# Halving the down weights of a fused decoder layer in four pieces in place of one

## The edit

The stage `w_down.0` becomes four, `w_down.0.0` to `w_down.0.3`, each of 512 columns. The first stands where the one stood, the second behind `c_xn.1`, the third behind `c_kv.1`, the fourth behind `c_xt.1`. The readers wait for four signals.

```diff
+DN_PARTS = 4
+DN_CH = (N_W2 - O_DN) // DN_PARTS
...
-    c_p.0.1.0 c_p.0.1.1 c_r.0.1 c_p.0.2.0 w_down.0 c_rb.0.0 c_xn.1 c_kv.1 c_p.0.2.1 c_kb.1.0 c_p.0.3.0 c_p.0.3.1
-    c_ns.2.0 c_o.0.0 c_ol.0.0 c_ns.2.1 c_ol.0.1 c_xt.1 c_rb.0.1 c_oh.0.0 c_oh.0.1 c_o.0.1 c_q.1.0 c_ng.1 c_w.0
+    c_p.0.1.0 c_p.0.1.1 c_r.0.1 c_p.0.2.0 w_down.0.0 c_rb.0.0 c_xn.1 w_down.0.1 c_kv.1 w_down.0.2 c_p.0.2.1 c_kb.1.0 c_p.0.3.0 c_p.0.3.1
+    c_ns.2.0 c_o.0.0 c_ol.0.0 c_ns.2.1 c_ol.0.1 c_xt.1 w_down.0.3 c_rb.0.1 c_oh.0.0 c_oh.0.1 c_o.0.1 c_q.1.0 c_ng.1 c_w.0
...
 # GpSimd
-                    pool.wait_ge(down_hi, 1)
-                    nc.gpsimd.tensor_tensor(dn["l"], dn_raw, dn["h"].bitcast(F), ALU.subtract).then_inc(down_split, 1)
+                    n, = a
+                    here = slice(n * DN_CH, (n + 1) * DN_CH)
+                    pool.wait_ge(down_hi, n + 1)
+                    nc.gpsimd.tensor_tensor(dn["l"][:, here], dn_raw[:, here], dn["h"][:, here].bitcast(F), ALU.subtract)\
+                        .then_inc(down_split, 1)
...
 # ScalarE
+                    n, = a
+                    here = slice(n * DN_CH, (n + 1) * DN_CH)
                     act.wait_ge(down_in, 16)
-                    nc.scalar.activation(dn["h"], dn_raw, ACT.Copy).then_inc(down_hi, 1)
+                    nc.scalar.activation(dn["h"][:, here], dn_raw[:, here], ACT.Copy).then_inc(down_hi, 1)
...
 # VectorE before its first gated product, TensorE before its first down matmul
-                        dve.wait_ge(down_split, 1)
+                        dve.wait_ge(down_split, DN_PARTS)
...
-                        pe.wait_ge(down_split, 1)
+                        pe.wait_ge(down_split, DN_PARTS)
```

## The computation

```python
x = x + _L0_attn_ref(_layernorm(x), Wq, Wk, Wv, Wo, Wvg, bvg, Wog, bog, Wqi, Wki, Wwi, bi)
x = x + _L0_xattn_ref(_layernorm(x), ctx_1024, ctx_1024, fside_BxSxS2_0, mask_BxSxS2_ik1, ...)
x = x + _L0_ffn_ref(_layernorm(x), gate_weight, e_score_correction_bias, gate_proj, up_proj, down_proj)

# _L0_ffn_ref
for e in range(E):                        # E = 8 experts, H = 256, I = 128
    combine_w = jnp.where(topk_idx == e, topk_weight, 0.0).sum(-1)
    g = xf @ gate_proj[e].T
    u = xf @ up_proj[e].T
    o = jax.nn.silu(g) * u @ down_proj[e].T
    y = y + combine_w[:, None] * o
```

## Where the time went without the edit

| what | value |
|---|---|
| median of 3 runs | 409.72 us (408.87 to 410.02) |
| the profiled execution's own time | 410.33 us |
| its span, slowest core (core 3) | 408.5 us |
| spans of the 8 cores | 405.6 to 408.5 us |
| busy share of the span | PE 91%, DVE 85%, ACT 65%, POOL 52% |
| mean granted TensorE clock, core 3 | 0.962 |

### Profiler output for the unedited kernel

How to read it: one execution, slowest core, us unless ns; L and a number is a source line. 1 busy time by engine, 2 the same in 40 slices (tenths; PEclk the granted TensorE clock), 3 DMA queues, 4 the chain that set the end, 5 groups by cost and what they waited for, 6 DMA issues and landing times. The chain is left out here.

```text
span 408.5 us, 9957 instructions; the slowest of 8 cores (405.6 to 408.5 us)
## 1 busy us (share of the span) xinstructions
PE 372.6 (91%) x3040; PEld 319.8 (78%) x3040; DVE 346.7 (85%) x1429; ACT 266.7 (65%) x868; POOL 211.4 (52%) x351
## 2 busy tenths in 40 slices
PE   0769899999999999999999798668999999999897
PEld 0658787889987989878888468356989898898796
DVE  2599998999999998999989756767999998998593
ACT  2572699955887659875899986136848646774141
POOL 2269359862957735788695645532073226206013
PEclk9988999999999999999999988776999999999999
DMA  7940200010001100000201003020001001100000
GB/s 196 293 148 2 78 3 2 2 59 21 2 2 41 39 2 2 2 1 2 57 2 37 2 2 115 8 52 5 2 17 34 28 4 25 39 2 2 26 2 27
DMA packets 10400, 14.13 MB, mean 35 GB/s; under 512 B 5004, under 2 KB 7916, under 8 KB 10220
## 3 DMA queue, kind: packets, MB, share of 16 engines
q1 hardware_dynamic: 10348, 13.49, 11.5%
HBM read 11.70 MB, written 1.05 MB: 31 GB/s over the span
## 5 line engine op out<-in xcount | busy, mean ns | idle before, releaser
L454 POOL TENSOR_TENSOR s_sm<-s_sm,s_rinv 128x512 f32<-128x512 f32 x64 | 66.5, 1062 | 28.5 <-DVE s_rinv L901 28.4
L610 ACT ACTIVATE s_sm<-s_sm,s_nm 128x256 f32<-128x256 f32 x128 | 63.5, 505 | 2.0 <-DVE s_nm L892 1.8
L892 DVE CUSTOM_DVE_ANT_0 s_sm<-s_ps,s_mb 128x256 f32<-128x256 f32 x128 | 47.8, 417 | 7.5 <-PE s_ps L1111 3.9
L624 ACT ACTIVATE s_pt<-s_ps 128x512 f32<-128x512 f32 x64 | 36.3, 594 | 10.3 <-PE s_ps L1111 8.3
L1879 PE MATMUL x_ps<-x_x2th,wh 128*128 128x256 f32 (+1 forms) x136 | 40.4, 297 | 1.5 <-DVE x_x2tl L1614 1.5
L1111 PE MATMUL s_ps<-idn,s_sm 128*128 128x128 f32 x256 | 37.3, 278 | 2.1 <-POOL s_sm L454 2.1
L1506 ACT ACTIVATE w_raw<-w_raw,nmx 128x120 f32<-128x120 f32 x96 | 36.5, 383 | 3.6 <-DVE nmx L1735 3.6
L1879 PE MATMUL x_ps<-x_x2tl,wh 128*128 128x256 f32 (+1 forms) x136 | 38.5, 283 | 0.0
L1879 PE MATMUL x_ps<-x_x2th,wl 128*128 128x256 f32 (+1 forms) x136 | 38.5, 283 | 0.0
L1449 POOL TENSOR_TENSOR x_hrl<-x_hf,x_hrh 128x256 fp32r<-128x256 f32 x32 | 23.1, 743 | 26.1 <-ACT x_hrh L1562 26.0
L1111 PEld LDWEIGHTS s_ps<-idn,s_sm 128*128 128x128 f32 x256 | 28.3, 141 | 9.6 <-issue 4.6
(11 more groups left out here) (234 smaller groups left out, 1288.5 us busy)
## 6 DMA issues: line engine op xcount, KB each, us to landing
w_raw<-in_w SPq DMA_DIRECT2D x8, 385.0 KB, 4.9
s_pt<-in_w SPq DMA_DIRECT2D x3, 512.0 KB, 8.4
s_g1t<-in_w SPq DMA_DIRECT2D x2, 512.0 KB, 10.7
s_sm<-in_w SPq DMA_DIRECT2D x2, 512.0 KB, 12.1
w_raw<-in_w SPq DMA_DIRECT2D x1, 1024.0 KB, 5.0
x<-in_x SPq DMA_DIRECT2D x1, 768.0 KB, 13.3
kbd<-front_r SPq DMA_DIRECT2D x48, 15.0 KB, 1.8
out_dram<-x_ob SPq DMA_DIRECT2D x3, 256.0 KB, 2.2
```

What stands on the lines that cost most here:

```text
L454: nc.gpsimd.tensor_tensor(two, two, rinv[:, u % DEEP, 2 * j:2 * j + 2].unsqueeze(2) .broadcast_to([P, 2, L]), ALU.mult).then_inc(pr_ready[ ...
L610: ins = nc.scalar.activation(sm[:, u % DEEP, h, :], sm[:, u % DEEP, h, :], ACT.Exp, bias=nm[:, u % DEEP, h:h + 1], scale=-1.0, accum_out=r ...
L624: fb.drained(nc.scalar.activation(pt[:, u % 2, :, j * 2 * P:(j + 1) * 2 * P], fb.bank(s)[:, :].rearrange("p (k n) -> p k n", k=T), ACT.Cop ...
L892: ins = nc.vector.tensor_tensor_reduce(out=sm[:, u % DEEP, h, :], in0=fb.bank(s)[:, i * L:(i + 1) * L], in1=mb[:, t, :], scale=-SCALE, sca ...
```

## Measured

Change in run time: -0.71%.

| | before | after |
|---|---|---|
| median of 20 runs | 410.13 us | 407.25 us |
| ratio, 95% interval | | 0.9929, 0.9912 to 0.9946 |
| profiled execution, its own time | 410.33 us | 406.19 us |
| its span, slowest core | 408.5 us | 404.4 us |
| median span of its cores | 407.4 us | 402.5 us |

The kernel is 0.7% faster, 410.13 x 0.0071 = 2.9 us. First the head of the page after, slowest core (core 2), and behind it the busy line of before (core 3). The numbers of matmuls and of VectorE's instructions are the same, and only the splitting adds three instructions each on ScalarE and GpSimd. So the gain is not in less work: the same instructions take less time, TensorE's 4.2 us less and VectorE's 2.3 us less.

The account below looks back on a forecast made before the run. Around 257 us TensorE bounds the kernel, waiting in program order for VectorE, held by GpSimd. Net 3.0 us from the gap after costs plus 1.1 us from the clock gave 409.7 - 4.1 = 405.6 us, range 402.6 to 408.6.

Parts of the forecast that it names:

- The gap: TensorE before the output matmuls: with GpSimd in four pieces VectorE gets in, taking away nearly all of 3.35 us idle.
- The clock: TensorE from 260.5 to 267: clock may stay at 1.00, at most 2.7 us, four chances in ten, entered as 1.1.
- The costs: ScalarE and GpSimd: three fixed costs each, and the fourth piece ahead of the first output halves; 0.3 us, mostly slack.
- From core to kernel: Whole kernel: the summed gain of 4.1 us is taken in full off the kernel's 409.7 us, giving 405.6 us.
- The rival: GpSimd's three adjoining pieces hold VectorE 3.4 us; only 1.1 us back, 411.1 us; slower by over 0.3%: 0.05.

## Review

### Why the prediction held, and which of its steps were mis-sized

It said 405.6 us with a range of 402.6 to 408.6 and a chance of 0.83 for faster; measured were 407.25 us. The gain is 2.9 us, where it had summed 4.1. Another 0.4 us of the distance is its starting point, 409.7 us from three runs, where 20 runs gave 410.13.

**The main cause is that GpSimd's one 2048-column subtraction held up VectorE's normalisation for its whole length.** It stretched one instruction of 0.41 us to 4.6 to 4.8 us on every core, and cut into four it stretches it to 1.36 to 1.38. With GpSimd's part alone in four the kernel took 0.993 of the time before (0.9904 to 0.9956); with ScalarE's part alone in four, VectorE was still held for 4.6 us on every core, and the feed-forward input was normalised 26.0 us into the second block, as before. Leaving the instruction whole and only moving it away from the normalisation gave 0.9946 (0.9917 to 0.9975), and no normalising instruction was held. The rest of the gain is the clock, which the shorter wait kept up (below). The Trainium skill ("SBUF — State Buffer", section "Who interferes with whom") says that VectorE and GpSimd share a pair of SBUF ports, and that whoever issues first has it for the whole instruction while the other is blocked. On VectorE's side it names tensor-scalar operations in a 2-port mode, and, where the GpSimd instruction reads SBUF, operations with two SBUF inputs. The traces agree: the SBUF-to-SBUF `x_neg` went from 0.28 to 1.36 us under a GpSimd instruction, `front_r<-front_f,front_r` with both inputs in SBUF from 0.43 to 0.59, while operations with an input in PSUM kept their 0.41 us under a GpSimd instruction of 4.57 us.

The steps one by one. The sum was 1.2 us too high; somewhat under 0.5 us of it is the costs, 0.8 us the way from a core's gain to the kernel's:

- *The gap.* The prediction had the normalisation end 3.4 us earlier, the bank of keys and values free with it, and nearly all of TensorE's 3.35 us gone. The eviction of that bank starts 3.25 us earlier in the median core (10.31 to 7.06 us behind the border, the start of the second block), and TensorE's gap is down to 0.7 us or none. Right.
- *The clock.* It gave four chances in ten that the clock stays at 1.00, worth 2.7 us at most. It stayed up on all eight cores: before, every core ran at least one of the two groups of 16 output matmuls at the lower level of 1.2 GHz (1.48 to 1.94 us), after it none does (1.07 us). But it brought less than 2.7 us: filling the idle time with matmuls that nobody reads, with VectorE held as before, moved the median core by 1.1 us and the kernel by a ratio of 0.9954 (0.9929 to 0.9979). The 1.1 us entered in the sum came out right by luck: it was four tenths of 2.7 us, and what happened was the whole event at less than half its price.
- *The costs.* This is the term that was mis-sized. The prediction took 0.3 us, for fixed costs and a fourth piece ahead of the first output halves, mostly in slack. From the end of VectorE's low half of the activations (`xntl`) to the eviction of the output projection the median core took 2.6 us before and takes 3.4 after. The added time stands in two VectorE instructions that are now themselves held. The fourth piece is what brings them under GpSimd: with all four pieces side by side and none ahead of the output halves, GpSimd does its instruction `x_xb<-x,front_f` 0.6 us earlier, the two are not held, and the output projection is evicted at 15.0 us in place of 15.8. The timeline of VectorE and then of GpSimd, core 0 of the changed kernel:

```profile
263.42 0.69 DVE L1727 TENSOR_TENSOR front_r<-front_f,front_r 128x256 fp32r<-128x256 f32 x1 [2.09 <-ACT front_r L1505]
264.03 0.79 DVE L1704 TENSOR_SCALAR x_neg<-front_f 128x240 f32<-128x240 int32 x1
```

```profile
262.53 1.29 POOL L1446 TENSOR_TENSOR x_xb<-x,front_f 128x512 f32<-128x512 f32 x1
263.78 0.90 POOL L1414 TENSOR_TENSOR front_r<-front_f,front_r 128x240 fp32r<-128x240 f32 x1
```

Before, these two took 0.43 and 0.28 us, and with the low half left out they take 0.43 and 0.28 again. So the cost is 0.26 + 0.51 = 0.8 us in place of 0.3, and the sum up to the normalisation of the feed-forward input closes: 3.25 + 1.2 - 0.8 = 3.65 us, where the median core moved by 3.7, from 26.0 to 22.3 us behind the border. The 1.2 us is the clock's: from the eviction of keys and values to the end of `xntl` the median core took 6.5 us before and takes 5.3 us after, and 5.3 us too with the idle time filled and nothing else changed.
- *From core to kernel.* The prediction took what a core gains for what the kernel gains. A typical core gains 3.7 us from the border to its end, the kernel 2.9 us. The time is that of the slowest core, and that one gained less: over 7 executions before and 19 after, the median core's span went from 407.25 to 403.0 us, 4.25 us, and the slowest core's from 408.5 to 405.4 us, 3.1 us. In the profiled execution the slowest core of the changed kernel lies 1.9 us over the median: it reaches the border 1.1 us later, and its first logits start at 18.7 us against 16.7 to 16.8 on the other seven, behind key-block transfers whose issue took 6.32 us, against 5.22 us on core 0. Why those transfers took longer, and why the cores of the changed kernel lie further apart in general, wasn't tried and stays open.
- *The rival.* Adjoining pieces would hold VectorE as one instruction does, with 411.1 us. With four adjoining pieces the longest held instruction was 1.36 to 1.52 us on all eight cores; on one core both normalising instructions were held, 2.80 us together. It did not happen.

What is left is small: with GpSimd's subtraction all but left out the median core ends 0.9 us earlier than with the change. The two other orders of the pieces that were tried were worse in the median core, by 0.6 us with the key blocks put first and 1.6 us with all four pieces ahead of them; in the kernel's time neither can be told from the change (one time of 406.28 us and a median of 407.3 us, against 407.25).

### What to carry to other kernels

When one instruction of VectorE takes ten times its median once, look for what GpSimd did in the same stretch: a long GpSimd instruction that reads and writes SBUF can cost VectorE its whole length, though neither waits for a semaphore of the other. Cut it, or place it over VectorE operations that read PSUM, and then look again, as a shift of one engine against the other makes new meetings. And an idle stretch of TensorE may cost more than its length, since the matmuls behind it can run at the lower clock; filling it with matmuls that nobody reads shows that part by itself.

### What the runs showed of the hardware

VectorE's held instruction does not wait for GpSimd's queue to empty: with three or four pieces standing side by side it was let in behind the first, after 1.36 to 1.38 us on 15 of 16 cores; on the last core two instructions were held by one piece each. GpSimd's pieces took 1.27 to 1.34 us each (1.44 once), where 4.52 / 4 is 1.13, so that the cutting itself costs GpSimd 0.6 us. The start times of the records do not settle which of the two is held: on core 3 of the kernel before, VectorE's instruction starts 0.09 us ahead of GpSimd's (254.46 and 254.55 us) and is the one that waits, 4.76 us.

26 matmuls of 256 columns that nobody reads, 3.36 us of them, made the kernel 0.46% faster. A later low stretch of the clock begins 18 to 28 us into the second block in every kernel here, whether or not the first is there. In the changed kernel the clock was at 1.00 from 261.5 to 268 us, where TensorE was busy for 3.37 of 6.50 us, and at 0.57 from 268 to 276.
